# A decoder layer on one core: load shares, store and turn orders, and opening transposes rearranged

## The chip, the cores and the metric

The kernel runs on one core of a Trainium2 chip. The metric is the device time of one execution in microseconds; the lower the better. Times are the median of three runs. Engines are named as in the profile: PE is TensorE, PEld its weight loads, DVE VectorE, ACT ScalarE, POOL GpSimd, SP SyncE, which issues most of the DMAs.

## What is computed

A decoder layer with three parts, each added to its input and normalised:

```python
x = layernorm(x + attn(x))        # 8 batches x 256 tokens, D = 256, 16 heads of 64, causal
x = layernorm(x + xattn(x, ctx))  # 3 iterations of slot attention over 120 context rows, with a GRU cell
x = layernorm(x + ffn(x))         # shared MLP (256 -> 1024 -> 256) plus top 2 of 8 experts of that size
```

In the last part a router (x @ gate_w + gate_b, softmax, top 2) weighs two experts per token. The output is x of 8 x 256 x 256 in f32. Matrix products use f16 pairs: each operand is cut into a high and a low part, and three of the four products are added (`split_matmuls`, L31).

## The kernel before

Three stages follow one another; all instructions are written out by hand per engine, so each engine's order is the order of the text. Semaphores tie them together.

**Attention** (to about 360 us) runs over stages j from -2 to 32, each two pairs of heads of one batch. TensorE does in each stage scores of j + 1, weighted values of j - 1, queries and keys of j + 2 (`project_qk`, two calls), the turn of probabilities, the output projection and values of j + 1 (`project_v`). Before the loop `turn_inputs` (L689) transposes x of batches 0 and 1, ScalarE writes the high and VectorE the low part. The weights Wq, Wk, Wv and Wo come by DMA and are cut into high (ACT L834) and low (DVE L931) shares, the list `CUTS`: first halves of Q, K, V, then second halves, then four of Wo. `HIGH_AT` and `LOW_AT` tell in which stage a share is cut. Two queues bring them: `attention_sync` on SP, `attention_loads` on ACT. The clears of the identity matrix (L121, POOL) release TensorE's first transposes. Meanwhile the experts' weights are cut in pieces and stored to DRAM (`halves`).

**Slot attention** (to about 565 us) works on four groups g of 512 tokens. Its last steps norm the groups: `norm_back` (L1078) transposes a group back into rows, VectorE adds and norms (L1085, L1109), `norm_forth` (L1116) transposes it forth, `norm_gate` makes the router's logits, and VectorE takes them (L1148).

**Feed-forward.** `ffn_tensor` runs m from 0 to 25: `up(m)` (6 matmuls of 512 columns), then what stands in `beside`, `down(m - 2)` (12 of 256), then what stands in `behind`; the shared MLP's blocks hide the work of the third and fourth group and the routing. SP's order (`ffn_sync`) is: 16 loads of 1 MB of the experts' weights, with the stores of the tokens' rows (`store_tokens`) between them at `STORE_AT`; VectorE starts its choice (`choose_experts`, L2022) when the first two stores are done. Then base rows (`store_base`), the second biases `b2e` (1 MB, L1810), and `turn_rows`, DMA transposes (L1768) of the gathered rows of a tile.

The expert loop (`experts_tensor`) runs over 39 tiles of 128 rows: `tile_pair(i + 2, i)` mixes the up product of one tile (L2266) with the down product of another (L2274, L2275). POOL gathers rows (L1739) and scatter-adds results (L2235); it gathers tile i only when the turn of tile i - 3 is done. The turn of tile i waits for its rows and, from tile 3 on, for the up product of tile i - 3. TensorE starts a tile's up product when its rows are turned.

Of the kernel before, what the change touches and what calls it, by code (L numbers as in the profile page):

```python
# [34 lines left out]
def decoder_layer(nc, a, out):  # L35
# [23 lines left out]
    with top:  # L59
# [186 lines left out]
        def prep_vector(n):  # L246
            bank = ps[:, 6, :]
            VE.wait_ge(xw_mm, n + 1)
            if n < TURNS:
# [4 lines left out]
                if k == 0:  # L254
                    if s == 0:
                        VE.wait_ge(w_lo, 10)
# [34 lines left out]
        def context_squares(b):  # L291
            if b == 0:
                SC.wait_ge(xw_in, 16 * NLOAD)
                SC.wait_ge(w_lo, 10)
            else:
                SC.wait_ge(c_sq, b)
# [165 lines left out]
        with ExitStack() as c:  # L462
# [20 lines left out]
            w_rest, w_hi, w_lo, bo_added = sem("w_rest"), sem("w_hi"), sem("w_lo"), sem("bo_added")  # L483
# [14 lines left out]
            FIRST, LAST = -2, STAGES  # L498
            X_EARLY = 2
# [4 lines left out]
            FIRST_COLS = INNER // 2  # L504
            CUTS = ((WQ, 0), (WK, 0), (WV, 0), (WQ, 1), (WK, 1), (WV, 1), (WO, 0), (WO, 1), (WO, 2), (WO, 3))
            HIGH_AT = {-2: (3,), -1: (4, 5), 0: (6,), 1: (7,), 2: (8,), 3: (9,)}
            LOW_AT = {-1: (3, 4), 0: (5, 6), 1: (7,), 2: (8,), 3: (9,)}

            def weight_part(t, n, h):
# [3 lines left out]
                return t[:, :, h * FIRST_COLS:(h + 1) * FIRST_COLS]  # L513
# [90 lines left out]
            def attention_sync():  # L604
# [4 lines left out]
                SY.dma_start(into[WQ][:, :, 0:FIRST_COLS], wv["q"][:, :, 0:FIRST_COLS]).then_inc(w_in[WQ], 16)  # L609
                SY.dma_start(into[WV][:, :, 0:FIRST_COLS], wv["v"][:, :, 0:FIRST_COLS]).then_inc(w_in[WV], 16)  # L610
                for n, k in ((WQ, "q"), (WK, "k"), (WV, "v")):
                    SY.dma_start(into[n][:, :, FIRST_COLS:INNER], wv[k][:, :, FIRST_COLS:INNER]).then_inc(w_rest, 16)
# [19 lines left out]
            def attention_loads():  # L632
                xv = a["x"].rearrange("b (t p) d -> p (b t) d", p=P)
                wv = {k: a[f"L0_attn_W{k}"].rearrange("(c p) n -> p c n", p=P) for k in "qkv"}
                into = [w[:, :].rearrange("p (c n) -> p c n", c=DC) for w in wst]
                SC.dma_start(into[WK][:, :, 0:FIRST_COLS], wv["k"][:, :, 0:FIRST_COLS]).then_inc(w_in[WK], 16)
                SC.dma_start(xs[:, 2:4, :], xv[:, 2:4, :]).then_inc(x_in[1], 16)
# [41 lines left out]
            def attention_tensor():  # L679
# [24 lines left out]
                def project_qk(n):  # L704
# [6 lines left out]
                    for k in range(2):  # L711
                        if n == 0:
                            PE.wait_ge(w_lo, k + 1)
                        if n == PAIRS // 2:
                            PE.wait_ge(w_lo, k + 4)
# [30 lines left out]
                def project_v(m):  # L746
# [7 lines left out]
                    elif m == 1:  # L754
                        PE.wait_ge(v_out, 1)
                    if m == DOUBLES // 2:
                        PE.wait_ge(w_lo, 6)
# [6 lines left out]
                def output_projection(m):  # L764
# [3 lines left out]
                    if b == 0:  # L768
                        PE.wait_ge(w_lo, 7 + slot // 2)
# [1800 lines left out]
```

## Time and profile before

| | us |
|---|---|
| median of three runs | 887.04 (886.42 to 890.16) |
| the profiled execution | 886.4 |
| its span, first to last instruction | 885.1 |
| TensorE busy | 852.3 |
| VectorE busy | 601.5 |
| ScalarE busy | 550.6 |
| GpSimd busy | 382.6 |
| mean granted TensorE clock | 0.995 |

The profiled execution is the one that all rows below are from. Positions are microseconds from the start of the span. A timeline row gives start, duration, engine, line, operation, output and input and how many were merged; in brackets stands the engine's idle time before the row and what ended it. Where an engine's name ends in q the row is the issue of a DMA, not its transfer.

### The profile page before, as it was taken

How to read it: one execution, taken by the hardware profiler on the slowest of the kernel's cores; microseconds unless marked ns; L12 is line 12 of the kernel's file. 1: busy time of each engine (PE TensorE's matmuls, PEld its weight loads, DVE VectorE, ACT ScalarE, POOL GpSimd, SP SyncE). 2: the span in 40 equal slices, each digit the busy share in tenths (PEclk: the TensorE clock that was granted, in tenths of full speed). 3: DMA queues.
4: the chain of work that ended last, by engine and by line, in shares of the span. 5: the costliest groups of instructions: out<-in, count | busy, mean ns of one | idle time of the engine just before them, and what ended most of it. 6: DMA issues, size and time to landing. Idle time of an engine off the chain costs nothing. (4 is left out here: it accounts for less than half of the span.)

```text
span 885.1 us, 22795 instructions
## 1 busy us (share of the span) xinstructions
PE 852.3 (96%) x8016; PEld 671.6 (76%) x8016; DVE 601.5 (68%) x1635; ACT 550.6 (62%) x1217; POOL 382.6 (43%) x492
## 2 busy tenths in 40 slices
PE   5999999999999999999999999999989999999996
PEld 3888788888878888767666666666768888887864
DVE  3667588776667685656666667889756666666655
ACT  4988777777676786665656655655335555554555
POOL 1634444343433465324444432545525454444433
PEclk9999999999999999999999999999999999999999
DMA  9733424343424331410000000299845566555426
GB/s 317 211 123 118 143 97 144 124 164 96 144 76 143 119 120 49 43 62 2 1 1 1 2 1 1 84 377 321 238 79 74 74 82 79 68 82 67 63 25 196
DMA packets 82811, 93.14 MB, mean 105 GB/s; under 512 B 38512, under 2 KB 67760, under 8 KB 82576
## 3 DMA queue, kind: packets, MB, share of 16 engines
q1 hardware_dynamic: 74671, 80.63, 29.4%
q0 software_dynamic: 7488, 10.27, 9.8%
q8 instruction: 70, 1.15, 0.5%
q10 hardware_dynamic: 544, 0.79, 0.3%
q14 instruction: 38, 0.30, 0.1%
HBM read 56.00 MB, written 30.56 MB: 98 GB/s over the span
## 5 line engine op out<-in xcount | busy, mean ns | idle before, releaser
L648 POOL TENSOR_SCALAR prob<-prob,rden 128x128 f32<-128x128 f32 (+1 forms) x256 | 123.2, 499 | 182.4 <-DVE rden L949 182.3
L843 ACT ACTIVATE prob<-prob,nmx 128x128 f32<-128x128 f32 (+1 forms) x256 | 113.2, 444 | 29.9 <-DVE nmx L943 29.9
L2266 PE MATMUL ps<-slots,e 128*128 128x128 f16 x1248 | 126.0, 220 | 0.1
L2353 ACT ACTIVATE slots<-slots 128x512 f32<-128x512 f32 x78 | 49.1, 630 | 114.3 <-DVE slots L2398 114.3
L2266 PEld LDWEIGHTS ps<-slots,e 128*128 x1248 | 101.8, 97 | 22.2 <-issue 1.3
L2274 PE MATMUL ps<-e,xT 128*128 x312 | 118.1, 381 | 0.0
L2235 POOL DMA_INDIRECT back_y<-xs,dst x39 | 65.5, 1680 | 106.7 <-DMA back_y<-xs,dst 64.8
L943 DVE CUSTOM_DVE_ANT_0 prob<-ps,mask 128x128 f32<-128x128 f32 (+1 forms) x256 | 73.7, 353 | 41.4 <-PE ps L730 41.4
L31 PE MATMUL ps<-xT,wqkv 128*128 128x256 f16 x768 | 97.3, 278 | 2.0 <-ACT slots L850 1.4
L31 PEld LDWEIGHTS ps<-xT,wqkv 128*128 128x128 f16 x768 | 73.4, 99 | 18.4 <-issue 6.8
L2275 PE MATMUL ps<-e,xT 128*128 x312 | 85.4, 274 | 0.0
L2398 DVE SCALAR_TENSOR_TENSOR slots<-ps,b1e 128x512 f32<-128x512 f32 x78 | 53.8, 691 | 34.2 <-PE ps L2266 33.7
L2403 DVE TENSOR_TENSOR xT<-slots,xT 128x1024 f16<-128x1024 f32 x39 | 47.8, 1225 | 39.9 <-ACT xT L2359 39.9
L2266 PE MATMUL ps<-routes,e 128*128 128x128 f16 x624 | 65.4, 222 | 4.9 <-DMA routes<-slots 3.8
L2266 PEld LDWEIGHTS ps<-routes,e 128*128 x624 | 52.2, 99 | 17.0 <-issue 6.0
L592 DVE SCALAR_TENSOR_TENSOR parted<-piece,parted 128x256 f16<-128x256 f32 x144 | 59.8, 463 | 0.0
L31 PE MATMUL ps<-an,wqkv 120*128 120x256 f16 x432 | 59.0, 272 | 0.6 <-POOL an L1477 0.6
L730 PE MATMUL ps<-slots 64*128 64x128 f32 (+1 forms) x512 | 52.7, 344 | 2.4 <-ACT slots L850 2.4
L31 PEld LDWEIGHTS ps<-an,wqkv 120*128 120x128 f16 x432 | 41.3, 99 | 16.5 <-POOL an L1477 2.6
L31 PE MATMUL ps<-wst,whh 128*128 128x512 f16 x216 | 52.5, 379 | 0.0
L31 PE MATMUL ps<-s,whh 128*128 128x512 f16 x216 | 52.5, 379 | 0.0
L956 DVE COPY pT<-ps 128x768 f32<-128x768 f32 x32 | 30.6, 957 | 31.6 <-PE ps L700 31.5
(274 smaller groups left out, 1898.5 us busy)
## 6 DMA issues: line engine op xcount, KB each, us to landing
halves<-parted SPq DMA_DIRECT2D x36, 512.0 KB, 2.9
piece<-in_L_ffn_ew SPq DMA_DIRECT2D x32, 512.0 KB, 4.5
e<-halves SPq DMA_DIRECT2D x16, 1024.0 KB, 10.4
piece<-in_L_ffn_sh_w SPq DMA_DIRECT2D x4, 512.0 KB, 8.8
sw<-halves SPq DMA_DIRECT2D x4, 512.0 KB, 6.4
xs<-back_y SPq DMA_DIRECT2D x8, 256.0 KB, 5.5
out<-xs SPq DMA_DIRECT2D x8, 256.0 KB, 2.2
xs<-in_x SPq DMA_DIRECT2D x1, 1536.0 KB, 11.8
```

Source lines behind the costliest of these rows:

```text
L31: mm = pe.matmul(out, w, x, start=first and n == 0, stop=last and n == len(products) - 1, **kw)
L592: VE.scalar_tensor_tensor(share(piece_part(q, 1)), share(like_part(q)), WS, share(piece_part(q, 0)), ALU.mult, ALU.subtract).then_inc(p_lo, 1)
L648: PO.tensor_scalar(prob[u][:, h, r], prob[u][:, h, r], rden[u][:, h, t:t + 1], 1.0, ALU.mult, ALU.mult).then_inc(normed, 1)
L730: mm = PE.matmul(ps[:, 2 + 2 * p + h, query_tile(t)], qk[p][r, 0, t * P:t * P + P], qk[p][r, 1, 0:(t + 1) * P], start=True, stop=True)
L843: SC.activation(at, at, ACT.Exp, bias=nmx[u][:, h, t:t + 1], scale=-1.0, accum_out=den[u][:, h, t:t + 1]).then_inc(exped, 1)
L943: VE.tensor_tensor_reduce(prob[u][:, h, r], ps[:, 2 + h, r], mask[:, r], -SCALE, HIGHEST, ALU.add, ALU.min, nmx[u][:, h, t:t + 1]).then_in ...
L2235: PO.indirect_dma_start(back_y, bass.IndirectOffsetOnAxis(ap=dst[:, i:i + 1], axis=0), yo[i % 2], None, compute_op=ALU.add).then_inc(rows_ ...
L2266: yield PE.matmul(ps[:, 2 * u + q, (k % 4) * P:(k % 4) * P + P], w[ch][h], xgT[i % TURNED][:, j * DC + ch, :], start=n == 0, stop=n == 3 * ...
L2274: yield PE.matmul(ps[:, 4 + u, :], he[u][0][:, k, :], w, start=k == 0, stop=False, skip_group_check=True)
L2275: yield PE.matmul(ps[:, 4 + u, 0:D], he[u][1][:, k, :], w[:, 0:D], start=False, stop=k == IC - 1, skip_group_check=True)
L2353: SC.activation(z, z, ACT.Gelu_apprx_tanh).then_inc(U_gelu, 1)
L2398: VE.scalar_tensor_tensor(z, ps[:, 2 * u + q, :].rearrange("p (k t) -> p k t", k=4), 1 / WS, bias, ALU.mult, ALU.add).then_inc(U_bias, 1)
```

## The change

Four edits:

- *Beginning.* Wq, Wk and Wv come in shares of 256, 256 and 512 columns (CUTS has 13 entries, one share of each more). Q's and V's first shares come by ACT's queue, K's first and x of batch 1 by SP's. A semaphore `w_more` tells of the second shares. TensorE does 16 transposes of the identity into bank 7, the turn of batch 0, then 16 more into bank 6. Batch 1 is turned at the end of stage -2, and its high and low parts move there too.
- *Token stores.* The stores of groups 0 and 1 are issued one load sooner, ahead of the seventh of the 16.
- *Group 3's `norm_back`* and group 2's `norm_forth` move from the end of block 5 and from beside block 6 to behind `down` of block 6.
- *Turn of tile 2* is issued ahead of the base rows of the last group and of the second biases.

```diff
-            FIRST_COLS = INNER // 2
-            CUTS = ((WQ, 0), (WK, 0), (WV, 0), (WQ, 1), (WK, 1), (WV, 1), (WO, 0), (WO, 1), (WO, 2), (WO, 3))
-            HIGH_AT = {-2: (3,), -1: (4, 5), 0: (6,), 1: (7,), 2: (8,), 3: (9,)}
-            LOW_AT = {-1: (3, 4), 0: (5, 6), 1: (7,), 2: (8,), 3: (9,)}
+            COLS = (slice(0, 2 * P), slice(2 * P, 4 * P), slice(4 * P, INNER))
+            CUTS = tuple((n, h) for h in range(3) for n in (WQ, WK, WV)) + tuple((WO, h) for h in range(4))
+            HIGH_AT = {-2: (3, 4), -1: (6, 7), 0: (8, 9), 1: (10,), 2: (11,), 3: (12,)}
+            LOW_AT = {-2: (3, 4), -1: (5, 6, 7), 0: (8, 9), 1: (10,), 2: (11,), 3: (12,)}
...
                 SY.dma_start(xs[:, 0:2, :], xv[:, 0:2, :]).then_inc(x_in[0], 16)
-                SY.dma_start(into[WQ][:, :, 0:FIRST_COLS], wv["q"][:, :, 0:FIRST_COLS]).then_inc(w_in[WQ], 16)
-                SY.dma_start(into[WV][:, :, 0:FIRST_COLS], wv["v"][:, :, 0:FIRST_COLS]).then_inc(w_in[WV], 16)
-                for n, k in ((WQ, "q"), (WK, "k"), (WV, "v")):
-                    SY.dma_start(into[n][:, :, FIRST_COLS:INNER], wv[k][:, :, FIRST_COLS:INNER]).then_inc(w_rest, 16)
+                SY.dma_start(into[WK][:, :, COLS[0]], wv["k"][:, :, COLS[0]]).then_inc(w_in[WK], 16)
+                SY.dma_start(xs[:, 2:4, :], xv[:, 2:4, :]).then_inc(x_in[1], 16)
+                for h, landed in ((1, w_more), (2, w_rest)):
+                    for n, k in ((WQ, "q"), (WK, "k"), (WV, "v")):
+                        SY.dma_start(into[n][:, :, COLS[h]], wv[k][:, :, COLS[h]]).then_inc(landed, 16)
...
-                SC.dma_start(into[WK][:, :, 0:FIRST_COLS], wv["k"][:, :, 0:FIRST_COLS]).then_inc(w_in[WK], 16)
-                SC.dma_start(xs[:, 2:4, :], xv[:, 2:4, :]).then_inc(x_in[1], 16)
+                SC.dma_start(into[WQ][:, :, COLS[0]], wv["q"][:, :, COLS[0]]).then_inc(w_in[WQ], 16)
+                SC.dma_start(into[WV][:, :, COLS[0]], wv["v"][:, :, COLS[0]]).then_inc(w_in[WV], 16)
...
-                for b in range(X_EARLY):
-                    turn_inputs(b)
+                for n in range(WARM):
+                    PE.transpose(ps[:, 7, n % 2 * 2 * P:n % 2 * 2 * P + P], ident[:, :], ident[:, :])
+                turn_inputs(0)
+                for n in range(WARM):
+                    PE.transpose(ps[:, 6, n % 4 * P:n % 4 * P + P], ident[:, :], ident[:, :])
...
                         project_qk(2 * (j + 2) + 1)
+                    if j == FIRST:
+                        turn_inputs(1)
...
+                    if j == FIRST:
+                        inputs_high(1)
+                        weight_high(5)
...
+                    if j == FIRST:
+                        inputs_low(1)
...
-            STORE_AT = {(3, 1): (0, 1), (4, 1): (2,), (5, 0): (3, 4)}
+            STORE_AT = {(3, 0): (0, 1), (4, 1): (2,), (5, 0): (3, 4)}
...
                 turn_rows(1)
+                turn_rows(2)
                 store_base(NG - 1)
                 SY.wait_ge(x_stored, 16 * STORED)
                 SY.dma_start(b2e, a["L0_ffn_eb2"].rearrange("(o e) d -> o e d", o=1).broadcast_to(
                     (P, E, D))).then_inc(b2e_in, 16)
-                turn_rows(2)
                 turn_rows(3)
...
-                          6: [lambda: norm_forth(2)],
...
-                behind = {5: [lambda: norm_gate(1)], 12: [counts], 13: [before],
+                behind = {5: [lambda: norm_gate(1)], 6: [lambda: norm_back(3), lambda: norm_forth(2)], 12: [counts], 13: [before],
...
-                    if m == 5:
-                        norm_back(3)
```

The waits on `w_lo` follow the new numbers of the shares (4 and 5 for the second share of Q and K, 6 for V's, 7 to 9 for the third shares, 10 and up for Wo's).

## Rows read from the trace of the kernel before

**Rows 1.** Page, busy time, share of the span and instructions of each engine.

```profile
PE 852.3 (96%) x8016; PEld 671.6 (76%) x8016; DVE 601.5 (68%) x1635; ACT 550.6 (62%) x1217; POOL 382.6 (43%) x492
```

**Rows 2.** Waits of PE: line, what it waited for, us in total, times, longest.

```profile
PE ps L689 <- DMA xs<-in_x: 7.8, 2, 5.6
```

**Rows 3.** Timeline of PE, 5 to 26 us.

```profile
5.58 1.08 PE L689 MATMUL ps<-ident,xs 128*128 128x128 f32 x4 [5.58 <-DMA xs<-in_x]
...
10.50 2.72 PE L31 MATMUL ps<-xT,wqkv 128*128 128x256 f16 x12 [0.55 <-DVE wqkv L931]
13.91 2.74 PE L31 MATMUL ps<-xT,wqkv 128*128 128x256 f16 x12 [0.69 <-ACT slots L850]
...
19.27 1.49 PE L31 MATMUL ps<-xT,wqkv 128*128 128x256 f16 x12
```

**Rows 4.** Timeline of all engines, 0 to 32 us: POOL, DVE, ACT.

```profile
1.57 0.28 POOL L121 TENSOR_SCALAR_AFFINE_SELECT ident<-ident 128x128 f32<-128x128 f32 x1 [0.26 <-POOL ident L119]
...
7.32 0.69 DVE L922 TENSOR_TENSOR xT<-ps,xT 128x512 f16<-128x512 f32 x1 [3.64 <-ACT xT L823]
8.04 2.01 ACT L834 ACTIVATE wqkv<-wst 128x1024 f16<-128x1024 f32 x2 [0.75 <-DMA wst<-in_L_attn_Wq]
...
18.41 0.29 DVE L943 CUSTOM_DVE_ANT_0 prob<-ps,mask 128x128 f32<-128x128 f32 x1 [5.19 <-PE ps L730]
```

**Rows 5.** By stretches: length, PE busy (instructions), granted clock, DMA share, GB/s.

```profile
105.00:106.00 1.00, 1.00 (x13) 0.50 0.00 0
...
576.00:577.00 1.00, 0.24 (x2) 1.00 1.00 397
...
647.00:648.00 1.00, 1.00 (x10) 0.53 0.48 153
...
649.00:650.00 1.00, 1.00 (x8) 0.50 0.86 173
650.00:651.00 1.00, 1.00 (x11) 0.76 0.88 235
```

**Rows 6.** Timeline of 560 to 605 us: PE, DVE and SP; last PE ahead of 105.

```profile
576.75 1.06 PE L1078 MATMUL ps<-ident,slots 128*128 128x128 f32 x8 [1.94 <-DVE mask L1148]
...
585.64 1.08 PE L1116 MATMUL ps<-ident,xs 128*128 128x128 f32 x8
...
600.31 0.46 PE L1929 MATMUL ps<-routes,mask 128*128 128x128 f32 x2 [1.25 <-DVE routes L2044]
...
582.58 2.77 DVE L1109 TENSOR_SCALAR xs<-xs,mv,rs 128x256 f32<-128x256 f32 x4
...
595.60 0.28 DVE L2022 TENSOR_REDUCE routes<-mask 128x16 f32<-128x128 f32 x1 [2.43 <-DMA rows_x<-routes]
...
586.51 1.59 SPq L1759 DMA_DIRECT2D rows_x<-routes  x2
...
103.68 1.05 PE L730 MATMUL ps<-slots 64*128 64x128 f32 x8 [1.67 <-ACT slots L850]
```

**Rows 7.** Timeline of 625 to 660 us: PE, POOL and SP.

```profile
634.33 8.19 PE L2266 MATMUL ps<-slots,e 128*128 128x128 f16 x96
646.36 0.35 PE L2266 MATMUL ps<-routes,e 128*128 128x128 f16 x3 [3.84 <-DMA routes<-slots]
...
659.20 1.00 POOL L1739 DMA_INDIRECT xg<-rows_x,dst  x1 [0.30 <-issue]
...
635.07 0.50 SPq L1810 DMA_DIRECT2D xs<-in_L_ffn_eb  x1
636.81 1.45 SPq L1768 DMA_TRANSPOSE routes<-slots  x1
```

**Rows 8.** A stretch of the expert loop, all engines; scatters (page 5); their waits by releaser.

```profile
700.00:750.00 50.00, 50.00 (x591) 42.47 (x588) 33.16 (x64) 24.98 (x37) 26.27 (x19) 1.00 0.58 74
...
L2235 POOL DMA_INDIRECT back_y<-xs,dst x39 | 65.5, 1680 | 106.7 <-DMA back_y<-xs,dst 64.8
...
DMA back_y<-xs,dst: 64.8, 24
```

## What the change is expected to do

> **What bounds the kernel now.** I read the page's busy line first: TensorE is busy 852.3 of 885.1 us [rows 1], so a step counts by what it does to TensorE's idle time, to its clock, or to the head and tail in which it has no work. Then the waits of TensorE, longest first: the reader is to see that the largest sum, 7.8 us, is for the first rows of x [rows 2]. The timeline of TensorE tells where the waits lie. In the head it has two short bursts of transposes and starts its first projection at 10.50 [rows 3]. Its clock is the lower of the two levels there by the durations: twelve 256-column matmuls take 2.72 and 2.74 us, and the same twelve at 19.27 take 1.49 [rows 3]. Later half-clock stretches do show: 0.50 at 105 us, after a wait of 1.67 that ended at 103.68, and 0.50 at 649, after one of 3.84, while an idle time of 1.94 that ended at 576.75 left the clock at 1.00 [rows 5 to 7]. In the first block of the shared FFN TensorE waits 1.94 and 1.25 us [rows 6]; before the expert loop it waits 3.84 [rows 7]. All four edits lie in these three places, and from each of them to the end TensorE works nearly without a gap (591 matmuls and 50.00 busy in 700 to 750 us [rows 8]), so a shift made there reaches the end.
>
> **1. Warmed beginning.** Added: 16 transposes as soon as the identity is there (1.57 + 0.28 = 1.85 us [rows 4]), 16 more behind the turn of batch 0. At the low clock four take 1.08 us [rows 3], the last one's drain within it, so 16 take 4.3 at most and about 3.7; at full speed eight take 1.08 [rows 6], so 16 about 2. The first burst ends at 5.6 to 6.1, where x lands (the first turn is at 5.58 [rows 3]): it is hidden but for half a microsecond at most. After 646.36, where work resumed without a gap, the clock was back at about 650.5 (half of the microsecond at 650, 0.53 in the one at 647 [rows 5, 7]), 4.1 later; after 10.50, with gaps of 0.69, it was full only by 19.27, up to 8.8 later [rows 3]. From 1.85 on the work is unbroken, so I put the rise near 6 (1.85 + 4.1), and near 10 at the latest, if transposes count as work. Then the second burst ends by 8.5.
>
> Moved and split: Q, K and V come in shares of 256, 256 and 512 columns. Today the high parts of two 512-column shares take 2.01 us from 8.04 [rows 4]; half of that is 0.5 each; their low parts I put at 0.65 each (VectorE takes 0.69 for the 512 columns of x [rows 4]). Low part of x ends at 8.01 (7.32 + 0.69 [rows 4]), the two first low parts at 8.7 and 9.3, so the first projection can run 8.7 to 10.1. With 0.69 between the projections as now [rows 3], the second runs 10.8 to 12.2 at full speed, then batch 1's turn (0.9) to 13.1, its high part to 13.7 and its low part to 14.4, which is queued on VectorE ahead of the first mask. That mask starts at 18.41 now [rows 4]: 4.0 us gained, of which 2.5 are the clock of the two projections (2.72 + 2.74 - 2 x 1.48).
>
> Given back: the schedule has one share more. VectorE gets a third share (0.65) between the first and second stage's masks, and ScalarE a 512-column share more (1.0, as in the 2.01 for two [rows 4]) at stage 0, ahead of the copy of queries and keys for which the third stage's scores wait. Both engines have short work between masks and exponentials there, so I charge 1.2 of the 1.65. DMA: by bytes the 3.5 MB ahead of Wo are the same, and x's rows stay first in their queue; nothing is charged. **Net -2.8 us**; -4.0 if the shares hide, -1.2 or worse if the clock comes late.
>
> **2. Base stores one load sooner.** The stores of the first two token groups are issued at 586.51 behind seven loads of 1 MB; VectorE starts to choose experts at 595.60 after waiting 2.43 us for them [rows 6]. With six loads ahead they have one load less in the queue, about 2.6 us at 397 GB/s [rows 5], so VectorE doesn't wait. TensorE waits for the last of its choices until 600.31, idle 1.25 [rows 6]. VectorE gains 2.4 and is done before TensorE comes at about 599.0: **-1.3 us**. The loads behind the stores come no later than the expert loop by far (over 10 us). If the stores still land late: 0.
>
> **3. Fourth group's transposes later.** Now TensorE waits 1.94 us with them for the logits of group 1 and starts them at 576.75 [rows 6]. Moved behind the next block's up and down products (1.3 each, from 574.8) they start at 577.4, and the wait is gone. But VectorE gets their result 0.6 later than from those of 576.75 [rows 6], so its chain to the scaled rows of group 3 (scale from 582.58 to 585.35 [rows 6]) ends no sooner, some 0.3 later; these rows are what the transposes of 585.64 [rows 6] turn. TensorE now comes to them 1.9 us early and waits 2.0 there. What was late next is exactly this: **0 us** (bounds -1.9, if VectorE's chain shortens too, and +0.3).
>
> **4. Third tile's turn first.** SP issues, after the turns of tiles 0 and 1, the last base rows, the 1 MB of second biases at 635.07 and then the turn of tile 2 at 636.81 [rows 7] and TensorE waits until 646.36 though it has ended tiles 0 and 1 at 634.33 + 8.19 = 642.5 [rows 7]. Moved ahead, the turn is issued at 636.8, when its rows are there, and the queue before it is then empty. No row gives a turn's own landing; today it takes 646.36 - 636.81 = 9.5 us with 1.5 MB ahead, of which 3.8 are those bytes at 397 GB/s, so I take at most 5.7 without them: 642.5 at the latest, as TensorE comes. The wait of 3.84 goes. With it goes the half-clock stretch of 3.4 us that follows (647.1 to 650.5; 8 matmuls in the microsecond at 649 [rows 5] against 591 / 50 = 11.8 [rows 8]); by 1.49 / 2.72 [rows 3] it costs 3.4 x 0.45 = 1.55. Sum 5.4.
> What is queued behind the turn on SP: base rows 3, the biases, and the turn of tile 3, now issued at about 639 with 1.5 MB ahead. By the row of today (landing 11.3 after the biases' issue of 635.07) it lands at 649.6 with that issue at 638.3; by bytes (639 + 3.8 for the 1.5 MB + 3.8 for itself, a middle of its bounds of 1.5 and 5.7) at 646.6. TensorE needs it at 642.5 + 5.4 = 648.0 (a pair is 64 matmuls at 11.8 per us). I charge 0.5, bounds 0 and 1.6. The biases land ahead of it, by about 646; VectorE first needs them when the down product of tile 0 is done, at 648. POOL's gather of tile 5 and all later ones wait for turns that come sooner. **-4.9 us** (-5.4 to -3.3).
>
> **Sum.** -2.8 - 1.3 + 0 - 4.9 = -9.0. The profiled execution took 886.4 (span 885.1); it becomes 877.4. The median of the three times, 887.04, is 0.6 above it: forecast 878.0.
>
> **Rivals.** (a) *Transposes don't wake the clock.* Speaks against it that 1.94 idle followed by transposes kept 1.00, where 1.67 followed by f32 matmuls fell [rows 5, 6]. For it: no stretch of the trace has transposes alone long enough. Then the second burst ends at 10.2 cold, two projections cost 2.7 again, and batch 1's turn, now between them and the scores, costs 0.9: the first mask comes at about 19.0, 0.6 late, and with 1.2 given back the head is +1.8. Total -4.4: 882.6.
> [...]
> (b) *The wait moves to tile 3.* Its turn lands at 649.6 or later and the idle drops the clock once more: of the 4.9 only 4.9 - 1.1 - 1.5 = 2.3 stay. Total -6.4: 880.6.
> (c) *The base stores don't do what they should*: the loads issued behind them share the engines, so that they land as late as now, and VectorE still starts at 595.6. Total -7.7: 879.3.
> (d) *Slower.* POOL's scatters wait for the one before in 24 of 39 cases, 64.8 us in all: 2.70 idle each, with 1.68 for the issue [rows 8] and 0.30 + 1.00 for the gather between [rows 7]: 5.68 us a round where TensorE needs 64 / 11.8 = 5.42 a pair. If the new order starts the loop such that every round waits, the loop lasts 38 x 0.26 = 9.9 us longer and the sum is +0.9: 887.9; at 5.8 a round it is 14.4 - 9.0 = +5.4: 892.4. It decides from 5.66 a round. Against it: in the other 15 cases the wait is not for a scatter, so the chain catches up again and again, and all of it shifts together.
>
> **How the numbers follow.** Chances: forecast 0.60, (a) 0.19, (b) 0.10, (c) 0.08, (d) 0.03. The forecast's own range is 875 to 880.5 (shares hidden: -1.2; a stretch at half clock more or less, as at 105 us: 1.6). To hold 8 in 10 it reaches over (b) and (c) into (a) with its own spread: 874.5 to 883.5. 0.5% is 4.4 us, about what a measurement of this kernel can tell from no change: the border is 882.6. Below it lie the forecast, (b), (c) and half of (a): 0.87; within it the other half and a little of (d): 0.11; above 0.02.
>
> **What would show it.** Step 1: two projections of about 1.48 each from 8.7 on and the first mask near 14.4; wrong if they take 2.7, or if the third stage's scores wait over 1.5. Step 2: no wait of VectorE ahead of its first choice and none of TensorE at the counts. Step 3: the wait of 1.9 gone ahead of the fourth group's transposes and one of 2.0 in its place ahead of the second set. Step 4: no idle time between the first two tiles and the pair, clock 1.00 throughout, at most 1.6 ahead of tile 3. The prediction is wrong above all if the head gains nothing or if the expert loop's rounds get longer than 5.5.

## The result and the profile after

The changed kernel takes 880.41 us (median of four, 879.82 to 882.47), the kernel before, on the same chip, 888.6 (886.42 to 890.35): a ratio of 0.9935, 95% interval 0.9909 to 0.9961, or 3.5 to 8.1 us less. The two medians lie 8.2 apart, but the four times of the kernel before spread over 3.9, so I go by the ratio. Measured once more on another chip the ratio was 0.9939 (0.9917 to 0.996). The forecast was 878.0 with a range of 874.5 to 883.5.

The profiled execution of the changed kernel took 882.47, with a span of 881.0; the spans of the other three were 878.4, 878.6 and 878.7. So the two spans that can be compared row by row, 885.1 and 881.0, differ by less than the medians do. This is the page's busy line, which answers to [rows 1]:

```profile
PE 855.7 (97%) x8048; PEld 677.8 (77%) x8048; DVE 601.2 (68%) x1638; ACT 550.5 (62%) x1220; POOL 383.4 (44%) x492
```

TensorE has 32 matmuls more (the two bursts) and is busy 3.4 us longer in a span that is 4.1 shorter. Its longest waits (line, what it waited for, us in total, times, longest), which answer to [rows 2]:

```profile
PE ps L733 <- ACT slots L860: 3.5, 4, 1.9
PE ps L1129 <- DVE xs L1122: 3.3, 2, 3.0
PE ps L31 <- ACT slots L860: 2.1, 2, 1.4
PE ps L789 <- POOL ident L121: 1.9, 1, 1.9
```

The wait of 7.8 for the rows of x is gone: the bursts cover it but for the 1.9 until the identity is there. A wait of 3.0 at L1129 is new. The timeline of the head, TensorE and then the first mask of VectorE (start, length, engine, line, operation, count, idle time before), beside [rows 3, 4]:

```profile
1.91 3.67 PE L789 MATMUL ps<-ident 128*128 128x128 f32 x16 [1.91 <-POOL ident L121]
5.38 1.06 PE L690 MATMUL ps<-ident,xs 128*128 128x128 f32 x4
6.23 2.72 PE L792 MATMUL ps<-ident 128*128 128x128 f32 x16
8.79 1.47 PE L31 MATMUL ps<-xT,wqkv 128*128 128x256 f16 x12
10.95 1.48 PE L31 MATMUL ps<-xT,wqkv 128*128 128x256 f16 x12 [0.69 <-ACT slots L860]
...
14.19 0.28 DVE L955 CUSTOM_DVE_ANT_0 prob<-ps,mask 128x128 f32<-128x128 f32 x1
```

The first burst takes 3.67, the second 2.72 for as many transposes, the first two projections 1.47 and 1.48 instead of 2.72 and 2.74: the clock rose inside the second burst. The first mask starts at 14.19 instead of 18.41.

Around the fourth group's normalization, beside [rows 6]; the last two rows are stretches (length, PE busy and matmuls, then PEld, DVE, ACT and POOL in the same way, granted clock, DMA share, GB/s), beside [rows 5]:

```profile
575.20 1.04 PE L1091 MATMUL ps<-ident,slots 128*128 128x128 f32 x8
...
584.63 1.92 PE L1129 MATMUL ps<-ident,xs 128*128 128x128 f32 x8 [3.04 <-DVE xs L1122]
586.34 2.36 PE L31 MATMUL ps<-sw,slots 128*128 128x256 f16 x12
...
599.56 0.39 PE L1942 MATMUL ps<-routes,mask 128*128 128x128 f32 x2
...
580.68 3.90 DVE L1122 TENSOR_SCALAR xs<-xs,mv,rs 128x256 f32<-128x256 f32 x4
...
593.22 0.19 DVE L1161 SCALAR_TENSOR_TENSOR mask<-ps,gb 128x32 f32<-128x32 f32 x1 [2.81 <-PE ps L31]
593.45 0.29 DVE L2032 TENSOR_REDUCE routes<-mask 128x16 f32<-128x128 f32 x1
...
580.61 2.31 POOL L1851 TENSOR_TENSOR slots<-slots 128x512 f16<-128x512 f32 x2
583.27 1.15 POOL L1851 TENSOR_TENSOR slots<-slots 128x512 f16<-128x512 f32 x1 [0.35 <-ACT slots L1992]
...
583.00:584.00 1.00, 0.00 (x0) 0.00 (x0) 1.00 (x3) 0.20 (x1) 0.73 (x1) 1.00 1.01 397
...
585.00:588.00 3.00, 3.00 (x16) 2.48 (x15) 3.00 (x5) 1.42 (x2) 0.00 (x0) 0.50 0.48 160
```

The waits of 1.94, 2.43 and 1.25 are gone: the back transposes at 575.20, the first choice at 593.45 and the counts at 599.56 start on time. In their place TensorE waits 3.04 for VectorE's scaling, which now takes 3.90 instead of 2.77, and its clock falls to 0.50 for three microseconds.

At the third tile, beside [rows 7]:

```profile
634.02 8.25 PE L2276 MATMUL ps<-slots,e 128*128 128x128 f16 x96
642.38 0.35 PE L2276 MATMUL ps<-routes,e 128*128 128x128 f16 x3
...
636.40 1.19 SPq L1781 DMA_TRANSPOSE routes<-slots  x1
637.64 0.58 SPq L1792 DMA_DIRECT2D back_y<-xs  x1
...
638.88 1.69 SPq L1781 DMA_TRANSPOSE slots<-xg  x1
```

The wait of 3.84 is gone without a remainder. To follow the gain I took the start of the same operations in both traces. The changed kernel is ahead by 4.2 at the first mask, by 2.7 at 50 us, by nothing from 73 to 102 us, by 2.85 from 113 us on, by 0.75 at the counts, 0.23 at the loop's first tile, 5.38 at tile 3, and then less and less: 4.37 at tile 11, 4.0 at the end.

The changes between 50 and 113 us come from two waits. In this execution the changed kernel has a wait of 1.89 at 61.14 with a half-clock stretch behind it, and it has only a short wait, without such a stretch, where the kernel before waits 1.67 and then runs at half clock [rows 5, 6]:

```profile
61.14 0.93 PE L733 MATMUL ps<-slots 64*128 64x128 f32 x8 [1.89 <-ACT slots L860]
...
64.00:65.00 1.00, 1.00 (x8) 0.49 (x5) 1.00 (x7) 1.00 (x6) 0.00 (x0) 0.50 1.07 336
...
102.40 0.93 PE L733 MATMUL ps<-slots 64*128 64x128 f32 x8 [0.42 <-ACT slots L860]
```

The first loses 2.6 us and the second brings 2.8. Neither lies at an edited place; whether the new order of the loads has a hand in them is open.

That the lead shrinks from tile 3 on was not in the forecast. It shows in ScalarE's casts of the hidden rows, of tiles 3 and 9 in the kernel before and then of tiles 4 and 10, at nearly the same times, in the changed one; six pairs lie between the two of each:

```profile
660.24 1.05 ACT L2359 CAST xT<-slots 128x1024 f16<-128x1024 f32 x1
...
691.92 1.05 ACT L2359 CAST xT<-slots 128x1024 f16<-128x1024 f32 x1
```

```profile
660.29 1.05 ACT L2369 CAST xT<-slots 128x1024 f16<-128x1024 f32 x1
...
692.89 1.04 ACT L2369 CAST xT<-slots 128x1024 f16<-128x1024 f32 x1
```

Before it was 31.68 / 6 = 5.28 us a pair, after it is 32.60 / 6 = 5.43, with TensorE busy all the time in both.

### The profile page after: what moved, and what is told of

Its sections match the earlier page's. It is cut to its first block and busy times, and to the rows that moved or that the text cites. A ratio compares the mean times of both kernels' runs of the same rounds, so it can differ in the third digit from the quotient of the medians.

```text
span 881.0 us, 22869 instructions
## 1 busy us (share of the span) xinstructions
PE 855.7 (97%) x8048; PEld 677.8 (77%) x8048; DVE 601.2 (68%) x1638; ACT 550.5 (62%) x1220; POOL 383.4 (44%) x492
## 5 line engine op out<-in xcount | busy, mean ns | idle before, releaser
L2245 POOL DMA_INDIRECT back_y<-xs,dst x39 | 68.8, 1765 | 100.0 <-ACT xs L2375 54.5
L31 PE MATMUL ps<-xT,wqkv 128*128 128x256 f16 x768 | 95.4, 275 | 2.1 <-ACT slots L860 2.1
L31 PEld LDWEIGHTS ps<-xT,wqkv 128*128 128x128 f16 x768 | 72.6, 98 | 17.0 <-issue 5.8
L31 PE MATMUL ps<-an,wqkv 120*128 120x256 f16 x432 | 59.0, 272 | 0.6 <-POOL an L1490 0.6
L31 PEld LDWEIGHTS ps<-an,wqkv 120*128 120x128 f16 x432 | 41.2, 99 | 16.5 <-POOL an L1490 2.8
L31 PE MATMUL ps<-wst,whh 128*128 128x512 f16 x216 | 52.6, 379 | 0.0
L31 PE MATMUL ps<-s,whh 128*128 128x512 f16 x216 | 52.5, 379 | 0.0
```

Source lines behind the costliest of these rows:

```text
L31: mm = pe.matmul(out, w, x, start=first and n == 0, stop=last and n == len(products) - 1, **kw)
L2245: PO.indirect_dma_start(back_y, bass.IndirectOffsetOnAxis(ap=dst[:, i:i + 1], axis=0), yo[i % 2], None, compute_op=ALU.add).then_inc(rows_ ...
```

## The experiments

Each time is a median, with the lowest and the highest; a ratio is that to the kernel before on the same chip. "Changed kernel" as a measure is the first run below. It shares its chip with three others: step 3 undone, step 4 undone, and both bursts out (the kernel before took 884.84 there). The rest ran on two other chips (886.37 and 886.7), and their times are compared by the ratio. A lead or lag at a position is read from one profiled execution of each kernel.

### The changed kernel again

> The changed kernel, unaltered, measured once more beside the variants of it. Expected: 880 us within 2, 7 to 9 us below the kernel before. Its profile should repeat the places read from the first one: first mask near 14.4, VectorE's first choice without a wait for a DMA, an idle time of TensorE of 3 us ahead of the transposes that prepare group 3's second norm near 585, no idle time ahead of the third tile near 642. If the half-clock stretches that follow idle times are a matter of luck, one or the other is missing here and the span is 878 to 879 instead of 881.

879.73 us (878.99 to 880.32), ratio 0.9939 (0.9917 to 0.996), span 877.7. The places are the same: first mask at 13.46, a wait of 3.04 before L1129, none at the third tile. Of the 3.3 by which the span is shorter than in the first trace, 0.7 lie in the head, where the second burst takes 1.91 us, not 2.72, and 1.7 between 59 and 100 us, where the first trace has a wait of 1.89 that ended at 61.14 and a half-clock stretch behind it. This execution is ahead of the kernel before by 2.45 from 61 to 100 us and by 5.2 from 110 us on. The moment at which the clock rises or falls is not the same in each execution.

### Step 3 undone

```diff
                 beside = {1: [lambda: norm_back(2)],
+                          6: [lambda: norm_forth(2)],
...
-                behind = {5: [lambda: norm_gate(1)], 6: [lambda: norm_back(3), lambda: norm_forth(2)], 12: [counts], 13: [before],
+                behind = {5: [lambda: norm_gate(1)], 12: [counts], 13: [before],
...
+                    if m == 5:
+                        norm_back(3)
```

> The changed kernel with the fourth group's back transposes where they were, ahead of the block's products (step 3 undone). Theory: in the changed kernel the step costs 2.6 us in the profiled execution, as its own wait of 1.94 is gone but one of 3.04 and a half-clock stretch of about 1.5 stand behind it at 585. Undone, the wait of 1.94 at 576 is back, the one at 585 is at most 0.3, the clock there stays 1.00, and the time is 1.1 to 2.6 us below the changed kernel (877.5 to 879). The wait is 3.04 rather than 2.0 because VectorE's scaling of the four rows takes 3.90 us when two of GpSimd's operations of hidden_low lie beside it, against 2.77 with one; here it should be near 2.8 again. Rival (the recorded forecast): both waits are equal, the step is worth 0 and the time is that of the changed kernel. A third: the half clock moves elsewhere, and the gain is 1.1 or less.

879.13 us (878.51 to 881.96), ratio 0.9938 (0.9914 to 0.9961). The place shows what was expected:

```profile
573.21 1.06 PE L1091 MATMUL ps<-ident,slots 128*128 128x128 f32 x8 [1.96 <-DVE mask L1161]
...
582.09 1.07 PE L1129 MATMUL ps<-ident,xs 128*128 128x128 f32 x8
...
579.02 2.78 DVE L1122 TENSOR_SCALAR xs<-xs,mv,rs 128x256 f32<-128x256 f32 x4
```

The 1.96 is back, the 3.04 is gone, the clock stays at 1.00. From 570 us to the loop's first tile this kernel goes from 1.24 behind the changed one to 0.62 ahead: step 3 costs 1.9 us in its place. The 3.90 of the changed kernel had three hidden_lows beside it and this 2.78 has two, not two and one as I expected. In the medians only 0.6 is seen, within the spread of both. So step 3 is no gain; that it is a loss is shown for its place alone.

### Steps 2 and 3 undone

```diff
-            STORE_AT = {(3, 0): (0, 1), (4, 1): (2,), (5, 0): (3, 4)}
+            STORE_AT = {(3, 1): (0, 1), (4, 1): (2,), (5, 0): (3, 4)}
```

and the edit of the run above.

> The changed kernel with the base stores one load later and the fourth group's back transposes where they were (steps 2 and 3 undone); to be set beside the variant with step 3 alone undone, so that the difference is the worth of the sooner stores without the trouble of step 3. Theory: 1.0 to 1.5 us above that variant; VectorE waits 2.4 us for the stores ahead of its first choice, TensorE 1.2 us at the counts. Rival: the wait for the stores is hidden anyway, 0 to 0.3 us, and VectorE's choice is late for TensorE by other work.

879.37 us (877.87 to 882.91), ratio 0.9937 (0.9914 to 0.9959), on another chip than the run above, whose ratio it shares. The rival holds:

```profile
591.76 0.29 DVE L2035 TENSOR_REDUCE routes<-mask 128x16 f32<-128x128 f32 x1 [1.38 <-DMA rows_x<-routes]
...
580.21 1.38 DVE L1122 TENSOR_SCALAR xs<-xs,mv,rs 128x256 f32<-128x256 f32 x4
...
579.15 1.16 POOL L1851 TENSOR_TENSOR slots<-slots 128x512 f16<-128x512 f32 x1
581.68 2.06 POOL L1851 TENSOR_TENSOR slots<-slots 128x512 f16<-128x512 f32 x1 [1.38 <-ACT slots L1995]
```

VectorE waits 1.38 for the stores, and TensorE comes to the counts at 596.75 as they are ready. The scaling takes 1.38 here: no hidden_low lies beside it.

### Step 2 undone

The edit of STORE_AT alone.

> The changed kernel with the base stores one load later (step 2 alone undone). Theory: the stores land 9.0 us after their issue instead of 7.0 or less (as in the kernel before and in the variant with steps 2 and 3 undone), VectorE waits 1.3 us for them, and of that 0.6 reaches TensorE at the counts, as it has 0.7 of room there: 0.3 to 0.9 us above the changed kernel. The forecast on record had 1.3. Rival: in the present order TensorE comes so late to the counts, by its wait of 3.04, that nothing of it is seen: 0.

879.8 us (879.53 to 883.73), ratio 0.9938 (0.9915 to 0.996). VectorE never waits for the stores; it waits for TensorE, which comes late from its 3.04 and a half-clock stretch behind them:

```profile
583.02 1.09 PE L1129 MATMUL ps<-ident,xs 128*128 128x128 f32 x8 [3.04 <-DVE xs L1122]
...
591.62 0.19 DVE L1161 SCALAR_TENSOR_TENSOR mask<-ps,gb 128x32 f32<-128x32 f32 x1 [2.82 <-PE ps L31]
```

The ratio is that of the changed kernel (0.9938 against 0.9939). Behind step 3, the sooner stores are worth nothing that shows.

### GpSimd's roots one block later

```diff
-                    if m == 3:
+                    if m == 4:
                         norm_root(2)
-                    if m == 5:
+                    if m == 6:
                         norm_root(3)
```

> The changed kernel with GpSimd's reciprocal roots for groups 2 and 3 behind one more hidden_low each, so that GpSimd makes that low part in the 6 us in which it now waits for the variances, and not beside VectorE's scaling of the rows. Theory: VectorE's four scalings take 1.4 us with nothing of GpSimd beside them and about 1.2 more for each hidden_low that falls there (1.38, 2.78 and 3.90 us so far). With one or at most two beside them they take 1.4 to 2.8 for group 3 instead of 3.90, TensorE waits 1.1 to 2.0 instead of 3.04 ahead of the transposes near 582, and the time is 1 to 2 us below the changed kernel (3 if the clock also stays 1.00 there). Rival: the scaling takes 3.90 for another reason; the wait stays at 3.0 and so does the time.

879.91 us (877.87 to 882.0), ratio 0.9928 (0.9906 to 0.995). By the ratio that is 1.0 less than the changed kernel, within the interval. The mechanism shows, and is smaller than expected: two hidden_lows still lie beside the scaling of group 3.

```profile
582.99 1.97 PE L1129 MATMUL ps<-ident,xs 128*128 128x128 f32 x8 [2.23 <-DVE xs L1122]
...
571.06 2.25 DVE L1122 TENSOR_SCALAR xs<-xs,mv,rs 128x256 f32<-128x256 f32 x4
...
579.85 3.08 DVE L1122 TENSOR_SCALAR xs<-xs,mv,rs 128x256 f32<-128x256 f32 x4
```

With 3.08 instead of 3.90 the wait is 2.23 instead of 3.04: microsecond for microsecond. The clock falls all the same, to 0.50 from 583 to 586 us.

### The same, and the second transposes of group 3 behind the next down product

```diff
-                          8: [lambda: norm_gate(2), lambda: norm_forth(3)],
+                          8: [lambda: norm_gate(2)],
...
-                behind = {5: [lambda: norm_gate(1)], 6: [lambda: norm_back(3), lambda: norm_forth(2)], 12: [counts], 13: [before],
+                behind = {5: [lambda: norm_gate(1)], 6: [lambda: norm_back(3), lambda: norm_forth(2)],
+                          8: [lambda: norm_forth(3)], 12: [counts], 13: [before],
```

> As the variant with the roots later, and the second transposes of group 3 behind the next down product (1.3 us later). Theory: TensorE's wait there falls to 0.3 or less and its clock stays at 1.00, but it then comes to the counts near 592 to 593, and the choice that they need is bound by the landing of the base stores: it starts at 588.5 to 590 and takes 5.4 us, so that TensorE waits 1 to 2 us at the counts. In sum 2 to 3 us below the changed kernel, 877 to 878. Rival: the wait at the counts eats all of it, or the base stores land later as more loads are in the queue, and the time is that of the variant with the roots alone, or more.

880.58 us (879.3 to 881.44), ratio 0.9938 (0.9919 to 0.9957), no gain over the changed kernel. The wait is 0.89 and the clock stays at 1.00; at the counts there is 0.37. But one wait later TensorE stands again:

```profile
607.70 0.37 PE L1957 MATMUL ps<-slots 128*128 128x39 f16 x8 [2.73 <-DVE slots L2130]
607.91 1.87 PE L31 MATMUL ps<-xT,sw 128*128 128x512 f16 x6
...
604.67 0.48 DVE L2123 TENSOR_TENSOR routes<-routes 128x312 f16<-128x312 f32 x1 [2.83 <-DMA rows_x<-xg]
```

VectorE waits 2.83 for the last token stores to land, and that is passed on with a half-clock stretch (0.50 from 609 to 612 us). At the loop's first tile this kernel is 0.75 behind the changed one. TensorE's waits here are 0.89, 0.37 and 2.73, 3.99 in sum, where the changed kernel on the other chip has the one of 3.04: they moved towards the stores and the table of tiles, and their sum did not fall. The rival holds.

### Step 4 undone

```diff
                 turn_rows(1)
-                turn_rows(2)
                 store_base(NG - 1)
...
+                turn_rows(2)
                 turn_rows(3)
```

> The changed kernel with the third tile's turn back behind the last base rows and the second biases (step 4 undone). [...] Rival (the recorded forecast): what is gained at the third tile stays to the end, the time is 4.9 to 5.4 us above the changed kernel, and the pairs take the same time in both.

883.52 us (882.32 to 887.0), ratio 0.9983 (0.9968 to 0.9998): 3.8 above the changed kernel, where the recorded forecast, the rival, has 4.9 to 5.4.

```profile
642.39 0.35 PE L2276 MATMUL ps<-routes,e 128*128 128x128 f16 x3 [3.03 <-DMA routes<-slots]
...
644.00:645.00 1.00, 1.00 (x9) 0.66 (x7) 0.87 (x3) 0.00 (x0) 0.00 (x0) 0.50 1.01 304
```

A wait of 3.03 and about three microseconds at half clock put it 4.50 behind the changed kernel at tile 3. Then its pairs take 5.28 up to tile 9, those of the changed kernel 5.43, so the pairs do not take the same time in both, and at tile 12 it is 3.50 behind, at the end 3.8. So 1.0 us is given back in the loop.

### Fewer and more columns in the loop

```diff
-                    yield PE.matmul(ps[:, 4 + u, 0:D], he[u][1][:, k, :], w[:, 0:D], start=False, stop=k == IC - 1,
+                    yield PE.matmul(ps[:, 4 + u, 0:P], he[u][1][:, k, :], w[:, 0:P], start=False, stop=k == IC - 1,
```

and, for more columns, ps[:, 4 + u, :] and the whole of w in the same place.

> The changed kernel with the low-part product of the experts' down projection on 128 columns instead of 256 (it leaves out the product of the rows' low part with the weights' high part for half of those columns). [...]
Fewer: 879.83 us (878.89 to 882.07), ratio 0.9931 (0.9907 to 0.9955), and 5.43 us a pair, as with all columns. More: 906.88 (905.17 to 908.73), ratio 1.0245 (1.0215 to 1.0275), and 6.13 a pair. The stretch of [rows 8], 700 to 750 us, with fewer columns and then with more:

```profile
700.00:750.00 50.00, 49.83 (x591) 42.19 (x588) 32.79 (x65) 25.08 (x37) 26.64 (x20) 1.00 0.53 73
```

```profile
700.00:750.00 50.00, 50.00 (x525) 34.60 (x523) 29.21 (x57) 21.72 (x32) 25.07 (x17) 1.00 0.43 66
```

Eight matmuls of a pair change their width. What a column takes of the array shows in the shared MLP of the changed kernel: from start to start a matmul of 512 columns takes 0.2155 us and one of 256 takes 0.1092 (means at L31 between 611 and 631 us), 0.106 for 256 columns more. So a pair has 0.43 us of array time less with fewer columns (8 x 0.106 / 2) and 0.85 more with more (8 x 0.106). With 0.43 less, as many matmuls pass as before, 591 in 50 us; with 0.85 more, fewer do. So with more columns the array sets the pace, and 6.13 - 0.85 = 5.28 is what it needs for the columns of the changed kernel, the same 5.28 that the pairs behind the wait take.

With the present columns or fewer a pair takes 5.43, whatever the columns: 64 matmuls with 64 weight loads at 42.5 ns each. Tiles 0 and 1 go at nearly that rate too, 96 of each in 8.25 us, or 43.0. It is not the weight loads by themselves, as the same 64 pass in 5.28 behind the wait. Nor is it GpSimd's scatters, the second rival: with fewer columns TensorE waits between 660 and 840 us only once, 1.4 us. The starts show where the time over the array's lies. From start to start a matmul of the loop takes 0.056, 0.109 or 0.216 us by its columns (128, 256, 512), 5.28 for the 64 of the changed kernel. Between 700 and 750 us some steps are longer, by up to 0.12 us in the changed kernel and 0.24 with fewer columns, 1.5 and 5.6 us in sum; with more columns none is. No wait for another engine or a DMA stands there. The trace gives "issue" for the idle time of the weight loads in this stretch, time in which nothing that it shows was waited for: 2.0 us in 11 cases with fewer columns, 0.2 in one case in the changed kernel, none with more. So far goes what the runs show of the supply of instructions that the two expectations speak of; how instructions reach TensorE no row shows.

### The bursts

```diff
-                for n in range(WARM):
-                    PE.transpose(ps[:, 7, n % 2 * 2 * P:n % 2 * 2 * P + P], ident[:, :], ident[:, :])
...
-                for n in range(WARM):
-                    PE.transpose(ps[:, 6, n % 4 * P:n % 4 * P + P], ident[:, :], ident[:, :])
```

Both out, the shares kept:

> The changed kernel without both bursts of 16 transposes of the identity; the three shares of queries, keys and values stay. Theory: transposes raise the clock, so without them the first two projections take about 2.7 us each at the lower level instead of 1.47, the first mask starts 2.5 us later (about 17) and the time is 2.3 to 3 us above the changed kernel: 882.5 to 883.5. Rival 1: the shares alone bring the gain, the clock would have risen by the projections anyway: within 0.5 us of the changed kernel. Rival 2: the shares hurt without a warm clock, as the third share comes late too: more than 3 us above it, as slow in the head as the kernel before or slower.

883.54 us (880.91 to 885.72), ratio 0.9981 (0.9964 to 0.9998), 3.8 above the changed kernel.

```profile
8.29 2.72 PE L31 MATMUL ps<-xT,wqkv 128*128 128x256 f16 x12 [2.09 <-DVE wqkv L939]
11.69 1.49 PE L31 MATMUL ps<-xT,wqkv 128*128 128x256 f16 x12 [0.69 <-ACT slots L856]
...
14.93 0.28 DVE L951 CUSTOM_DVE_ANT_0 prob<-ps,mask 128x128 f32<-128x128 f32 x1
```

Only the first projection is at half rate here; the second is at full rate without any burst, and the first mask is 1.5 late, not 2.5. Against the kernel before, whose first mask starts at 18.41, it is still 3.5 early, and 1.95 of that is left from 62 to 100 us: this is what the new shares and the moved turn of batch 1 bring without the bursts. By the profiled pair the bursts are worth 2.8 at the end, by the medians 3.8. Five of its twelve executions had a mean clock of 0.992 and took 883.8 to 885.7, while the changed kernel was at 0.994 or more in each of six; so part of the 3.8 seems to lie in clock lost behind the head. Why the head has a say in that is open.

The first burst alone:

> The changed kernel with the first burst of 16 transposes and without the second. If the clock rises by how long TensorE has been at work since about 1.9 us, the first projection at 8.8 runs at full speed all the same or falls to half for its first part: 1.5 to 2.7 us, and the time is 0 to 1.2 us above the changed kernel. If only the second burst carries the clock over to the first projection, both projections take about 2.7 us and the time is that of the variant without any burst, 2.3 to 3 us above the changed kernel.

883.03 us (880.42 to 885.03), ratio 0.9959 (0.9941 to 0.9977). After 2.09 us without work the first projection takes 2.72, as without any burst:

```profile
8.53 2.72 PE L31 MATMUL ps<-xT,wqkv 128*128 128x256 f16 x12 [2.09 <-DVE wqkv L941]
```

The first mask is 1.7 behind the changed kernel's.

The second burst alone:

> The changed kernel with the second burst of transposes and without the first. If transposes raise the clock and what counts is that TensorE works without a gap up to the first projection, the second burst runs at half speed at first (3 to 4 us from 5.9), pushes the first projection to 9 to 10, which then runs partly or wholly at full speed; the time is 0.3 to 1.5 us above the changed kernel. If the second burst does nothing but delay a cold first projection (2.7 us), the time is 3 us or more above it, like the variants without the second burst or worse.

882.94 us (882.27 to 885.75), ratio 0.9965 (0.995 to 0.998). Both projections are at full speed, the first one late:

```profile
5.14 1.08 PE L690 MATMUL ps<-ident,xs 128*128 128x128 f32 x4 [5.14 <-DMA xs<-in_x]
6.02 3.58 PE L790 MATMUL ps<-ident 128*128 128x128 f32 x16
9.44 1.48 PE L31 MATMUL ps<-xT,wqkv 128*128 128x256 f16 x12
```

Transposes raise the clock here: behind 20 of them and nothing else the first matmuls of another kind run at full rate, twelve in 1.48 us and not in 2.72. In the profiled execution the head is 1.4 behind the changed kernel's; by the ratios the time is 2.3 above it, where I expected 0.3 to 1.5, a difference within the intervals. A further 1.7 comes at 314 us, where ScalarE waits 2.42 for a piece of weights and TensorE for it; the run with the first burst alone loses as much there. So in the head either burst alone brings nothing: 1.7 and 1.4 behind, where without any burst it is 1.5. The ratios (0.9959 and 0.9965, between 0.9939 with both and 0.9981 with none) are too coarse to tell the two from either end.

## Why the prediction was right, and where not

880.4 lies 2.4 above the forecast of 878.0 and within its range. That it also lies within the forecast's own spread of 875 to 880.5, by 0.1, is luck: the ratios give -5.4 to -5.8, and with these the 887.04 on record becomes 881.3 to 881.6. The sum of -9.0 was too good. The terms of steps 2, 3 and 4 were, and that of step 1 was met in part by chance.

**Step 1, -2.8.** Transposes do raise the clock, as the forecast had it. First mask forecast 14.4, found 14.19; projections 1.48 each, found 1.47 and 1.48. Rival (a), that transposes don't wake the clock, is refuted by the second burst alone, with projections of 1.48 and 1.48; the forecast had weighed it at 0.19. By the starts of the transposes, 0.21 us apart at first and then 0.11, the rise came between 7.7 and 8.0 in the first execution and at 5.4 in the second; the forecast had near 6, and 10 at the latest.

Two things agree by chance. The forecast gave 2.5 of its 4.0 at the first mask to the clock; the bursts bring 1.5 of it, as the second projection is fast without them, and the shares and moves bring 3.5, not 1.5. And the net of 2.85 that the first trace shows from 113 us on is the 2.7 at 50 us less a half-clock stretch that the changed kernel has and plus one that the kernel before has. What the head brings without these stretches is 2.7 (first trace at 50 us) or 2.45 (second trace, 61 to 100 us); with the stretch of the kernel before it is 5.2 in the second trace. The forecast had allowed for one such stretch, with 1.6.

**Step 2, -1.3.** The wait went where it was said, but it isn't worth 1.3. The forecast added steps 2 and 3 as if they didn't meet. What TensorE loses ahead of the counts by step 3 (3.04 - 1.94 + 1.5 = 2.6) gives VectorE's choice more time than the wait for the stores had taken from it: without step 2 the ratio is the same (0.9938 against 0.9939), and with both undone too (0.9937). The row of 1.25 in [rows 6] was also no fixed price: with both steps undone in the changed kernel the scaling, late by the half-clock stretch behind the wait of 1.97, fell between two of GpSimd's operations and took 1.38 rather than 2.77, and the wait at the counts was gone by itself.

**Step 3, 0, bounds -1.9 to +0.3.** This step failed, and outside its bounds. That the wait would reappear ahead of L1129 was right. Its size was not: I took VectorE's scaling with its 2.77 as fixed, though [rows 6] gave it for one placement only. The mis-sized term is this duration. Over the runs it was 1.38 with no hidden_low of GpSimd beside it, 2.25 with one, 2.77 to 3.08 with two, 3.90 with three. The moved step put it beside three. The second part of the loss, 1.5 us of clock, I had left out although I counted such a stretch in step 4: behind a wait of 2.0 it was to be feared as well (after 1.94 the clock stayed in [rows 5, 6], with steps 2 and 3 undone it fell after 1.97).

**Step 4, -4.9, bounds -5.4 to -3.3.** At the place it was -4.96 (0.23 ahead at tile 0, 5.19 at tile 2), and no wait moved to tile 3, so rival (b) is out. The term was too large for another reason: 1.0 us is given back, as undoing the step shows (4.50 at tile 3, 3.50 at tile 12). The forecast said that a shift made there reaches the end since TensorE works without a gap, and took 64 / 11.8 = 5.42 us a pair for all pairs. A TensorE without a gap is not always one at the pace of its array: for the columns of a pair the array needs 5.28 (6.13 - 0.85, by the run with more columns), and 5.43 was measured with 12288 columns and with 11264. The pairs behind the wait of 3.84 and its half-clock stretch go at 5.28 up to tile 9. Between 652 and 690 us the steps from start to start are in sum 1.1 us longer than the array's 0.056, 0.109 and 0.216 in the changed kernel (1.0 in its second trace), 0.0 in the kernel before and 0.1 with step 4 undone. So what is given back is measured, and so is where it lies; why the steps are not longer behind a wait is not shown. For the sum: 4.9 - 1.0 = 3.9, and 3.8 was measured.

**The sum.** In the first trace step 1 gave 2.85, steps 2 and 3 together cost 1.3 (of the 2.07 by which the changed kernel was ahead at 572 us 0.75 were left at the counts) and step 4 gave 3.9, 5.4 in all. Less the 0.8 lost between 141 and 572 us and the 0.5 in a wait at 611, where no edit lies, this is the 4.1 between the two spans. That the ratios give 5.4 as well is in part chance, by what is said of step 1.

By subtraction the medians don't close: bursts 3.8 and step 4 3.8 are 7.6 of a gain of 5.4, so that the shares of queries, keys and values and steps 2 and 3 together would cost 2.2, with an interval as wide as that. The traces have step 3 at a cost of 1.9, but the shares at a gain: without the bursts the kernel is 1.95 ahead of the kernel before from 62 to 100 us, ahead of all other edits. Why the medians give the bursts more than the 1.5 of the head is open.

Rival (d) did not come: behind tile 2 no round of the loop is longer than 5.52 but those up to tiles 12 and 32 (5.77 and 6.80), and the kernel before has such rounds too (5.76 at tile 22 and 6.53 at tile 32).

## What to carry to other kernels

Before you give a wait on an engine its full price, ask what follows it: if that stretch is bound by something other than the engine's own work, part of the wait can come back. Here the pairs took 5.43 us where the array needs 5.28, and of the 4.50 lost at tile 3 1.0 came back. When a step moves work between engines, look at which operations of VectorE and GpSimd come to lie beside one another, since a duration read from one placement does not hold in the next. Price edits that feed the same chain together, with each alone undone, not as a sum. And follow a lead along the whole trace before you credit it to an edit: here one wait with its half-clock stretch, in one execution or the other, was worth as much as step 1.

## What the runs showed of the hardware that was not expected

VectorE's scaling of four rows of 256 values, both operands in SBUF, took 1.38 us with nothing of GpSimd beside it and about 0.8 more for each of GpSimd's subtractions beside it (2.25, 2.77 to 3.08, 3.90). GpSimd loses too: its 1.16 became 2.06 (steps 2 and 3 undone) and 2.08 (step 3 undone, and the kernel before) beside VectorE's subtractions.

TensorE with a weight load for each matmul took 42.5 ns an instruction, 85 ns a matmul, whether the matmuls of a pair had 11264 or 12288 columns in all, and 6.13 / 64 = 96 ns with 14336. With 128 columns in every matmul it was 8.25 / 96 = 86 ns.

The granted clock in the profile's rows stood at 1.00 in the heads of these traces, while work ran at half its rate there: the projections at 10.50 and 13.91 in the kernel before (2.72 and 2.74 us), the first burst in the changed one (3.67). There the durations are to be read, not the row. And a wait just under 2 us was followed by a stretch at half clock in one execution and not in the next: after 1.74 (both bursts out), 1.94 (the kernel before) and 1.96 (step 3 undone) it stayed at 1.00, after 1.67 (the kernel before), 1.89 (the changed one) and 1.97 (steps 2 and 3 undone) it fell to 0.50.
